# Edge attributes transposed once ahead of three graph layers, in a four-stage graph network on one NeuronCore

## The chip, the core and the metric

The kernel runs on 1 core of one Trainium2 chip. The metric is the device time of one execution in microseconds (us). The five engines are named as the profile names them: PE is TensorE's matmul side and PEld its weight load, DVE is VectorE, ACT is ScalarE, POOL is GpSimd, SP is SyncE, which here only issues DMAs. A name with q behind it (SPq, PEq) is an engine's sequencer, the part that waits for semaphores and hands out instructions.

## The reference, cut to what matters

There are 3125 nodes with 128 features and 100000 edges, sorted by their target node `dst`. Four graph layers follow one another, each with a residual and a layer norm: a transformer convolution, a mean aggregation, a GINE-like network of three rounds, and an attention layer. The change lies in the third:

```
h  = x @ W_enc + b_enc
ea = edge_attr @ W_ee + b_ee              # 16 attributes an edge -> 128
for i in range(3):
    m    = relu(h[src] + ea) * edge_weight
    aggr = segment_sum(m, dst)
    z    = (1 + eps[i]) * h + aggr
    z    = relu(batchnorm(z @ W1[i] + b1[i]))
    h    = relu(z @ W2[i] + b2[i])
```

`ea` is the same in all three rounds. It isn't kept (100000 x 128 floats): each round forms it again from the 16 attributes.

## The kernel before, in words

Every stage of the program is a block: each engine has its own list of instructions, ordered against the others by semaphores alone, and all engines meet at a barrier at the block's end. Behind each block POOL clears the block's semaphores (`fresh` returns them, `retire` clears them), and then starts on its own work in the next one.

The GINE part is made of one block `gine_prep`, and then three times the blocks `gine_edges` and `gine_nodes`.

Edges lie "naturally": partition p holds edges p*784 to p*784+783, 784 a partition (J). `ea_nat` is the tile of all attributes, 128 partitions x 784*16 floats, loaded in `gine_prep` (line 1151). A unit is 8 edges of each partition (UNIT), so there are 98 units (UNITS), and unit j's attributes are the 128 columns `ea_nat[:, j*P:(j+1)*P]`.

`gine_edges` works through the units in order:

- POOL gathers the source rows h[src], 8 indirect DMAs a unit (line 1241), into a ring of 6 buffers `got`. It may be 6 units ahead of DVE's add (semaphore `z_done`).
- PE transposes unit j's attributes into one of two banks of PSUM (`turn`, line 1274), ACT copies them into one of three small tiles `ea_T` (line 1264), and PE multiplies this by `w_blocks`, a block form of W_ee, in two products of 512 columns each (line 1281), into one of three pairs of banks, `msg`. A pair comes free when the scan three units back is done (`run_done`). PE turns unit j+2 behind the products of unit j.
- DVE adds the gathered rows to `msg` (line 1307; it waits for the gathers and the products), carries the last sum of the unit before in (line 1294), applies relu and the edge weight (line 1313), and forms running sums by a scan (line 1301). The scan of unit j-1 stands behind the relu of unit j.
- ACT also spreads the scan's 0/1 factors (line 1266) and copies the sums into row order (line 1258).
- SP stores the rows, 512 KB a unit, to `run_tab` (line 1249).

`gine_nodes` gathers the last running sum of each node (line 1358), runs the two dense layers with transposes in between, and stores the new h to `h_tab`, from which the next round's gathers read.

`gine_prep` loads indices, weights and attributes through SP's queue and adds the edge bias to h and stores that to `h_tab`; DVE and PE meanwhile derive the flags of the sorted segments. SP's end of the block waits for the stores of h_tab, for the small weights, and for the attributes. `node_linear` runs ahead of it.

Of the kernel before, what the change touches and what calls it, by code (L numbers as in the profile page):

```python
# [17 lines left out]
ALU = mybir.AluOpType  # L18
# [3 lines left out]
P = 128  # L22
N = 3125
E = 100000
D = 128
# [49 lines left out]
def later(eng, sem, value):  # L75

    if not isinstance(value, int) or value > 0:
        eng.wait_ge(sem, value)


def build(nc, a, out):
    ctx = ExitStack()
    with ctx:
# [10 lines left out]
        ident, shift_in, shift_back, upper, ones = (sb(n, P) for n in ("ident", "shift_in", "shift_back", "upper", "ones"))  # L94
# [12 lines left out]
        psum = ctx.enter_context(nc.psum_tensor("psum", [P, 8 * 512], F32))  # L107
        bank = [psum[:, i * 512:(i + 1) * 512] for i in range(8)]
# [9 lines left out]
        def fresh(ph, *names):  # L118

            count[0] += 1  # L120
            sems = [nc.alloc_semaphore(f"{n}_{count[0]}") for n in names]

            def retire():
                for s in sems:
                    nc.gpsimd.sem_clear(s)
                    nc.release_semaphore(s)
            ph.callback(retire)
            return sems
# [53 lines left out]
        ring, prod, pv = area(38000 - 4096, 4096), area(38000, 1024), area(39024, 1024)  # L182
# [916 lines left out]
        weight_nat, same_nat = area(o + J, J), area(o + 2 * J, J)  # L1099
# [22 lines left out]

        UNIT = 8
        UNITS = J // UNIT

        def gine_prep():

            with ExitStack() as ph:
                cleared, idx_in, ea_in, w_in, step, to_pe, from_pe, h_ready, tab_out = fresh(
                    ph, "cleared", "idx_in", "ea_in", "w_in", "gine_prep", "to_pe", "from_pe", "h_ready", "tab_out")  # L1130
                colB, row0 = small[:, 700:708], small[:, 710:711]
# [3 lines left out]
                with nc.Block() as block:  # L1135
# [23 lines left out]
                    @block.tensor  # L1159
                    def _(pe):  # L1160
                        pe.wait_ge(to_pe, 1)
                        nc.tensor.matmul(bank[0][:, 0:1], shift_in[:, :], vn1_nat[:, J - 1:J], start=True, stop=True).then_inc(from_pe, 1)
                        pe.wait_ge(to_pe, 2)
                        nc.tensor.matmul(bank[1][:, 0:1], shift_back[:, :], same_nat[:, 0:1], start=True, stop=True)
                        nc.tensor.matmul(bank[2][:, 0:1], shift_in[:, :], fs_nat[:, J - 1:J], start=True, stop=True).then_inc(from_pe, 1)
                        pe.wait_ge(to_pe, 3)
                        for k in range(2):
                            ins_ = nc.tensor.matmul(bank[4 + k][:, 0:P], srows[:, k * P:(k + 1) * P], ident[:, :], start=True, stop=True)
                        ins_.then_inc(from_pe, 1)
                        nc.tensor.matmul(bank[6][:, 0:1], upper[:, :], in_all[:, 0:1], start=True, stop=True).then_inc(from_pe, 1)  # L1170

                    @block.vector
                    def _(dve):
# [43 lines left out]
                        link(nc.vector.tensor_scalar(last_idx[:, :], before, float(ROWS_NAT), None, ALU.add))  # L1217


        RING, DEEP, ROWS = 6, 3, 4  # L1220

        def gine_edges():

            with ExitStack() as ph:
                slot_in = dma_sems(*[f"slot{k}" for k in range(RING)])
                run_out = dma_sems(*[f"run_out{k}" for k in range(ROWS)])
                tr_done, copied, spread, mm_done, z_done, m_done, carried, run_done, row_done = fresh(
                    ph, "tr_done", "copied", "spread", "mm_done", "z_done", "m_done", "carried", "run_done", "row_done")
                got = [area(k * UNIT * D, UNIT * D) for k in range(RING)]
                sums_ft = [area(6400 + k * UNIT * D, UNIT * D) for k in range(DEEP)]  # L1230
                inner_x = [area(40048 + k * UNIT * D // 2, UNIT * D // 2).bitcast(BF) for k in range(DEEP)]
                rows_out = [t[:, k * UNIT * D:(k + 1) * UNIT * D] for t in (run, ring) for k in range(2)]
                ea_T = [ring[:, 2 * UNIT * D + k * P:2 * UNIT * D + (k + 1) * P] for k in range(DEEP)]
                msg = [psum[:, k * UNIT * D:(k + 1) * UNIT * D] for k in range(DEEP)]
                with nc.Block() as block:
                    @block.gpsimd
                    def _(pool):
# [15 lines left out]
                    @block.scalar  # L1253
                    def _(act):
                        def rows(j):
                            act.wait_ge(run_done, j + 1)
                            later(act, run_out[j % ROWS], 16 * (j // ROWS))
                            nc.scalar.copy(rows_out[j % ROWS].rearrange("p (t f) -> p f t", f=D), sums_ft[j % DEEP].rearrange("p (f t) -> p f t", t=UNIT)).then_inc(row_done, 1)  # L1258

                        for j in range(UNITS + 2):  # L1260
                            if j < UNITS:
                                act.wait_ge(tr_done, j + 1)
                                later(act, mm_done, j - DEEP + 1)
                                nc.scalar.copy(ea_T[j % DEEP], bank[6 + j % 2][:, 0:P]).then_inc(copied, 1)  # L1264
                                later(act, run_done, j - DEEP + 1)
                                nc.scalar.copy(inner_x[j % DEEP].rearrange("p (f t) -> p f t", t=UNIT), inner[:, UNIT * j:UNIT * (j + 1)].unsqueeze(1).to_broadcast([P, D, UNIT])).then_inc(spread, 1)  # L1266
                            if j > 1:
                                rows(j - 2)

                    @block.tensor  # L1270
                    def _(pe):
                        def turn(j):
                            later(pe, copied, j - 1)
                            nc.tensor.transpose(bank[6 + j % 2][:, 0:P], ea_nat[:, j * P:(j + 1) * P], ident[:, :]).then_inc(tr_done, 1)
                        turn(0)
                        turn(1)
                        for j in range(UNITS):
                            pe.wait_ge(copied, j + 1)
                            later(pe, run_done, j - DEEP + 1)
                            for k in range(2):  # L1280
                                ins_ = nc.tensor.matmul(bank[2 * (j % DEEP) + k][:, :], ea_T[j % DEEP], w_blocks[:, k * 512:(k + 1) * 512], start=True, stop=True)  # L1281
                            ins_.then_inc(mm_done, 1)
                            if j + 2 < UNITS:
                                turn(j + 2)

                    @block.vector
                    def _(dve):
                        by_feature = lambda t: t.rearrange("p (f t) -> p f t", t=UNIT)

                        def carry_in(j):  # L1290
                            dve.wait_ge(m_done, j + 1)
                            if j > 0:
                                dve.wait_ge(run_done, j)
                                nc.vector.scalar_tensor_tensor(msg[j % DEEP][:, ::UNIT], sums_ft[(j - 1) % DEEP][:, UNIT - 1::UNIT], same_nat[:, UNIT * j:UNIT * j + 1],
                                                               msg[j % DEEP][:, ::UNIT], ALU.mult, ALU.add).then_inc(carried, 1)

                        def sums(j):
                            later(dve, carried, j)
                            dve.wait_ge(spread, j + 1)
                            later(dve, row_done, j - DEEP + 1)  # L1300
                            nc.vector.tensor_tensor_scan(sums_ft[j % DEEP], inner_x[j % DEEP], msg[j % DEEP], 0.0, ALU.mult, ALU.add).then_inc(run_done, 1)  # L1301

                        for j in range(UNITS + 1):
                            if j < UNITS:
                                dve.wait_ge(slot_in[j % RING], 16 * UNIT * (j // RING + 1))
                                dve.wait_ge(mm_done, j + 1)
                                nc.vector.tensor_tensor(by_feature(msg[j % DEEP]), by_feature(msg[j % DEEP]),  # L1307
                                                        got[j % RING].rearrange("p (t f) -> p f t", f=D), ALU.add).then_inc(z_done, 1)
                            if j > 0:
                                carry_in(j - 1)  # L1310
                            if j < UNITS:
                                dve.wait_ge(z_done, j + 1)
                                nc.vector.scalar_tensor_tensor(by_feature(msg[j % DEEP]), by_feature(msg[j % DEEP]), 0.0,  # L1313
                                                               weight_nat[:, UNIT * j:UNIT * (j + 1)].unsqueeze(1).to_broadcast([P, D, UNIT]), ALU.max, ALU.mult).then_inc(m_done, 1)
                            if j > 0:
                                sums(j - 1)
# [392 lines left out]
```

## Time and profile before

| | us |
|---|---|
| median of 3 runs (lowest, highest) | 6584.64 (6583.74, 6596.83) |
| the profiled execution | 6589.41 |
| its span, first to last instruction | 6587.7 |
| GINE part: first load of `gine_prep` to the end of the third `gine_nodes` | 2934.6 to 6141.0 |
| busy in the span: PE / PEld / DVE / ACT / POOL | 3332.1 / 2046.6 / 4171.2 / 1504.4 / 4147.1 |
| mean granted TensorE clock | 0.672 of full speed |

The span is that of the profiled execution; what lies around it is 1.7 us. Positions are given in us from the span's start.

### The profile page before, as it was taken

To read this page: it belongs to the slowest core of one execution; us is meant where nothing else is said; L and a number is where in the kernel's file an instruction comes from. 1 tells how busy PE (TensorE), PEld (TensorE's weight loads), DVE (VectorE), ACT (ScalarE), POOL (GpSimd) and SP (SyncE) were. 2 spreads that over 40 slices of the span, in tenths; PEclk is the share of its full clock that TensorE was granted. 3 is DMA by queue.
4 is the path that set the end of the run, shared out by engine and by line. 5 is a ranking of instruction groups with operands and counts; after the bars stand their busy time and mean duration, and the time that the engine had idled before them with its cause. 6 is when DMAs were issued, how large, how long until landed. Compare 5 with 4: busy or idle time off the path is not lost. (4 is left out here: it accounts for less than half of the span.)

```text
span 6587.7 us, 52760 instructions
## 1 busy us (share of the span) xinstructions
PE 3332.1 (51%) x13794; PEld 2046.6 (31%) x13796; DVE 4171.2 (63%) x5389; ACT 1504.4 (23%) x3071; POOL 4147.1 (63%) x4239
## 2 busy tenths in 40 slices
PE   3477777746777776553333333333333333333263
PEld 2355655534555555231111111111112111111231
DVE  5577777766777777554555554555554555555597
ACT  0122222201222221002323232232322232322121
POOL 0477777727777775116777775777775777776220
PEclk7677777776777777775565656656665566665686
DMA  0476666627666664543333332333332333333241
GB/s 21 140 206 194 198 195 195 188 75 205 199 197 197 194 195 121 211 131 100 107 104 104 106 104 82 104 106 104 103 107 82 100 107 103 107 103 102 112 159 60
DMA packets 539815, 878.22 MB, mean 133 GB/s; under 512 B 85125, under 2 KB 382577, under 8 KB 531358
## 3 DMA queue, kind: packets, MB, share of 16 engines
q0 software_dynamic: 167968, 479.61, 25.3%
q1 hardware_dynamic: 371576, 395.35, 18.6%
q8 instruction: 127, 2.08, 0.1%
q14 instruction: 144, 1.18, 0.1%
HBM read 553.95 MB, written 320.67 MB: 133 GB/s over the span
## 5 line engine op out<-in xcount | busy, mean ns | idle before, releaser
L1241 POOL DMA_INDIRECT big<-h_tab,big x2352 | 2224.6, 946 | 815.1 <-issue 815.1
L1281 PE MATMUL psum<-big 128*128 128x512 f32 x1176 | 1085.6, 1078 | 1786.3 <-ACT big L1264 1785.9
L635 POOL DMA_INDIRECT big<-kv_tab,big x1664 | 1648.5, 991 | 533.5 <-issue 497.7
L1307 DVE TENSOR_TENSOR psum<-psum,big 128x1024 f32<-128x1024 f32 x294 | 555.5, 1890 | 1366.2 <-DMA big<-h_tab,big 1366.2
L1281 PEld LDWEIGHTS psum<-big 128*128 128x128 f32 x1176 | 343.1, 322 | 2364.1 <-ACT big L1264 2059.8
L1258 ACT COPY big<-big 128x1024 f32<-128x1024 f32 x294 | 563.4, 1916 | 2102.6 <-DVE big L1301 2102.6
L764 PE MATMUL psum<-big 128*128 128x136 f32 x3328 | 706.6, 364 | 502.3 <-DVE big L822 316.9
L764 PEld LDWEIGHTS psum<-big 128*128 128x128 f32 x3328 | 606.7, 256 | 599.1 <-issue 570.6
L674 ACT COPY big<-psum 125x128 f32<-125x128 f32 x1408 | 376.5, 267 | 1485.8 <-PE psum L720 1415.4
L1301 DVE TENSOR_TENSOR_SCAN big<-big,psum 128x1024 f32<-128x1024 bf16 x294 | 669.0, 2276 | 0.1
L712 PE MATMUL psum<-big 128*128 x4992 | 580.7, 264 | 105.8 <-DVE big L793 105.7
L720 PE MATMUL psum<-big 128*128 128x128 bf16 x1408 | 567.3, 403 | 100.2 <-ACT big L674 52.3
L809 DVE TENSOR_TENSOR big<-psum,big 128x512 f32<-128x512 f32 x416 | 286.7, 689 | 418.4 <-DMA big<-kv_tab,big 376.3
L712 PEld LDWEIGHTS psum<-big 128*128 128x128 bf16 x4992 | 444.6, 116 | 194.8 <-issue 111.5
L1499 POOL DMA_INDIRECT big<-snap_tab,small x60 | 129.9, 2164 | 429.9 <-PE psum L1538 270.3
L1313 DVE SCALAR_TENSOR_TENSOR psum<-psum,big 128x1024 f32<-128x1024 f32 x294 | 359.3, 1222 | 0.4
L845 DVE SCALAR_TENSOR_TENSOR big<-big,psum 128x136 f32<-128x136 f32 x832 | 292.5, 352 | 50.8 <-PE psum L764 6.5
L1266 ACT CAST big<-big 128x1024 bf16<-128x1024 f32 x294 | 304.1, 1034 | 0.0
L822 DVE TENSOR_TENSOR big<-big,small 128x512 f32<-128x512 f32 x416 | 286.2, 688 | 0.0
L814 DVE TENSOR_TENSOR big<-big 128x512 f32<-128x512 f32 x416 | 284.8, 685 | 0.0
L819 DVE TENSOR_REDUCE big<-big 128x32 f32<-128x512 f32 x416 | 282.4, 679 | 0.7
L720 PEld LDWEIGHTS psum<-big 128*128 128x128 bf16 x1408 | 209.0, 148 | 208.4 <-issue 160.0
(389 smaller groups left out, 3295.7 us busy)
## 6 DMA issues: line engine op xcount, KB each, us to landing
run_tab<-big SPq DMA_DIRECT2D x294, 512.0 KB, 2.8
snap_tab<-big SPq DMA_DIRECT2D x176, 448.0 KB
item_tab<-big SPq DMA_DIRECT2D x208, 272.0 KB, 3.9
big<-loc_tab SPq DMA_DIRECT2D x104, 512.0 KB, 4.6
big<-h_tab,big POOLq DMA_INDIRECT x2352, 2.5
big<-kv_tab,big POOLq DMA_INDIRECT x1664, 3.4
snap_tab<-big SPq DMA_DIRECT2D x176, 52.0 KB
kv_tab<-big SPq DMA_DIRECT2D x10, 640.0 KB, 2.9
```

The source lines that it names most:

```text
L635: nc.gpsimd.indirect_dma_start(out=kv[:, b % SLOTS, k, :], out_offset=None, in_=kv_tab, in_offset=bass.IndirectOffsetOnAxis(ap=src_item[:, ...
L674: nc.scalar.copy(snaps[0:125, n % 16 * P:(n % 16 + 1) * P], bank[7][0:125, 0:P]).then_inc(snapped, 1)
L712: ins_ = nc.tensor.matmul(bank[b % 2][:, k * P:(k + 1) * P], hot_T[b // 4 % 2][:, (b % 4 * 4 + k) * P:(b % 4 * 4 + k + 1) * P], q3[:, j * ...
L720: nc.tensor.matmul(bank[7][:, 0:P], key_hot[n // 8 % 2][:, n % 8::8], lo_hot[n // 8 % 2][:, n % 8::8], start=first_c + n == 0, stop=True, ...
L764: ins_ = nc.tensor.matmul(region(2 * b + i), hot[b % 2][:, k * P:(k + 1) * P], va[b % 2][:, k, :], start=s == 0, stop=s == 1)
L1241: nc.gpsimd.indirect_dma_start(out=got[j % RING][:, k * D:(k + 1) * D], out_offset=None, in_=h_tab, in_offset=bass.IndirectOffsetOnAxis(ap ...
L1258: nc.scalar.copy(rows_out[j % ROWS].rearrange("p (t f) -> p f t", f=D), sums_ft[j % DEEP].rearrange("p (f t) -> p f t", t=UNIT)).then_inc( ...
L1266: nc.scalar.copy(inner_x[j % DEEP].rearrange("p (f t) -> p f t", t=UNIT), inner[:, UNIT * j:UNIT * (j + 1)].unsqueeze(1).to_broadcast([P, ...
L1281: ins_ = nc.tensor.matmul(bank[2 * (j % DEEP) + k][:, :], ea_T[j % DEEP], w_blocks[:, k * 512:(k + 1) * 512], start=True, stop=True)
L1301: nc.vector.tensor_tensor_scan(sums_ft[j % DEEP], inner_x[j % DEEP], msg[j % DEEP], 0.0, ALU.mult, ALU.add).then_inc(run_done, 1)
L1307: nc.vector.tensor_tensor(by_feature(msg[j % DEEP]), by_feature(msg[j % DEEP]), got[j % RING].rearrange("p (t f) -> p f t", f=D), ALU.add) ...
L1313: nc.vector.scalar_tensor_tensor(by_feature(msg[j % DEEP]), by_feature(msg[j % DEEP]), 0.0, weight_nat[:, UNIT * j:UNIT * (j + 1)].unsquee ...
```

## The change

- In `gine_prep`, PE transposes all 98 units behind its other work there, four units into one bank (`TURNS`: 24 groups of four and one of two), turn about in banks 3 and 7; ACT copies each group back over the same columns of `ea_nat` in one instruction. Both are new instructions in that block, and two new semaphores order them. PE waits for the attributes' load first.
- In `gine_edges`, the transposes, the copies into `ea_T` and their two semaphores are gone. The products take `ea_nat` as their stationary operand directly.
- The two banks that the transposes used become a fourth pair for `msg` (`AHEAD` = 4). The sums and the spread factors keep three buffers (`DEEP`).

```diff
+        TURNS = [(j, min(j + 4, UNITS)) for j in range(0, UNITS, 4)]
         def gine_prep():
+                ea_turned, ea_back = fresh(ph, "ea_turned", "ea_back")
...
                     @block.tensor
+                        pe.wait_ge(ea_in, 16 * 3)
+                        pe.wait_ge(cleared, 7)
+                        for n, (lo, hi) in enumerate(TURNS):
+                            later(pe, ea_back, n - 1)
+                            for j in range(lo, hi):
+                                ins_ = nc.tensor.transpose(bank[3 + 4 * (n % 2)][:, (j - lo) * P:(j - lo + 1) * P], ea_nat[:, j * P:(j + 1) * P], ident[:, :])
+                            ins_.then_inc(ea_turned, 1)
+
+                    @block.scalar
+                    def _(act):
+                        for n, (lo, hi) in enumerate(TURNS):
+                            act.wait_ge(ea_turned, n + 1)
+                            nc.scalar.copy(ea_nat[:, lo * P:hi * P], bank[3 + 4 * (n % 2)][:, 0:(hi - lo) * P]).then_inc(ea_back, 1)
...
-        RING, DEEP, ROWS = 6, 3, 4
+        RING, DEEP, ROWS, AHEAD = 6, 3, 4, 4
         def gine_edges():
-                msg = [psum[:, k * UNIT * D:(k + 1) * UNIT * D] for k in range(DEEP)]
+                msg = [psum[:, k * UNIT * D:(k + 1) * UNIT * D] for k in range(AHEAD)]
...
                     @block.scalar
-                                act.wait_ge(tr_done, j + 1)
-                                later(act, mm_done, j - DEEP + 1)
-                                nc.scalar.copy(ea_T[j % DEEP], bank[6 + j % 2][:, 0:P]).then_inc(copied, 1)
...
                     @block.tensor
-                        def turn(j):
-                            later(pe, copied, j - 1)
-                            nc.tensor.transpose(bank[6 + j % 2][:, 0:P], ea_nat[:, j * P:(j + 1) * P], ident[:, :]).then_inc(tr_done, 1)
-                        turn(0)
-                        turn(1)
                         for j in range(UNITS):
-                            pe.wait_ge(copied, j + 1)
-                            later(pe, run_done, j - DEEP + 1)
+                            later(pe, run_done, j - AHEAD + 1)
                             for k in range(2):
-                                ins_ = nc.tensor.matmul(bank[2 * (j % DEEP) + k][:, :], ea_T[j % DEEP], w_blocks[:, k * 512:(k + 1) * 512], start=True, stop=True)
+                                ins_ = nc.tensor.matmul(bank[2 * (j % AHEAD) + k][:, :], ea_nat[:, j * P:(j + 1) * P], w_blocks[:, k * 512:(k + 1) * 512], start=True, stop=True)
                             ins_.then_inc(mm_done, 1)
-                            if j + 2 < UNITS:
-                                turn(j + 2)
```

On DVE only the index of `msg` changes, from `j % DEEP` to `j % AHEAD`.

## Rows read from the trace of the kernel before

**Rows 1.** The page's costliest groups: busy, mean ns | idle before, and its releaser.

```profile
L1241 POOL DMA_INDIRECT big<-h_tab,big x2352 | 2224.6, 946 | 815.1 <-issue 815.1
L1307 DVE TENSOR_TENSOR psum<-psum,big 128x1024 f32<-128x1024 f32 x294 | 555.5, 1890 | 1366.2 <-DMA big<-h_tab,big 1366.2
```

**Rows 2.** Line 1241 in the first edge layer: ns min/median/max, first and last start.

```profile
L1241 POOL DMA_INDIRECT big<-h_tab,big x784: 941/947/962, 2981.9 to 3961.3; - x196
```

**Rows 3.** Timeline, some two units of the first edge layer: start, duration, [idle before <-releaser].

```profile
3311.13 3.68 PE L1281 MATMUL psum<-big 128*128 128x512 f32 x4 [5.16 <-ACT big L1264]
...
3314.30 1.88 DVE L1307 TENSOR_TENSOR psum<-psum,big 128x1024 f32<-128x1024 f32 x1 [5.28 <-DMA big<-h_tab,big]
...
3323.49 1.90 DVE L1307 TENSOR_TENSOR psum<-psum,big 128x1024 f32<-128x1024 f32 x1 [3.64 <-DMA big<-h_tab,big]
```

**Rows 4.** Groups by line over the whole span: the work that the change takes out.

```profile
L1274 PE MATMUL psum<-ident,big 128*128 128x128 f32 x294 | 110.5, 378 | 31.0 <-PEq L1135 22.6 <-PEq L1337 8.4
L1264 ACT COPY big<-psum 128x128 f32<-128x128 f32 x294 | 86.1, 293 | 79.5 <-PE psum L1274 79.5
```

**Rows 5.** Line 1358, POOL's gathers of the first node stage: the same columns.

```profile
L1358 POOL DMA_INDIRECT big<-run_tab,last_idx x25: 943/947/982, 3984.5 to 4014.6; - x25
```

**Rows 6.** Timeline, end of `gine_prep` and start of the first edge layer.

```profile
2957.63 0.43 PE L1170 MATMUL psum<-small,upper 128*128 128x1 f32 x2
...
2980.67 0.29 PEld L1274 LDWEIGHTS psum<-ident,big 128*128 128x128 f32 x2 [22.70 <-issue]
...
2981.94 0.96 POOL L1241 DMA_INDIRECT big<-h_tab,big  x1 [56.65 <-issue]
```

**Rows 7.** SP's queue by line at the end of `gine_prep`: ns, first and last start.

```profile
L1157 SPq EVENT_SEMAPHORE  x1: 28/28/28, 2976.5 to 2976.5; - x1
L1135 SPq COMPARE_BRANCH  x1: 33/33/33, 2980.3 to 2980.3; - x1
```

**Rows 8.** A window at the end of `gine_prep`: us, busy of five engines, PEclk, DMA share, GB/s.

```profile
2971.00:2972.00 1.00, 0.00 (x0) 0.00 (x0) 0.00 (x0) 0.00 (x0) 0.00 (x0) 0.50 0.01 3
```

**Rows 9.** Timeline of `node_linear` before `gine_prep`, second step: five transposes and their copies.

```profile
2908.86 1.08 PEld L1075 LDWEIGHTS psum<-ident,big 128*128 128x128 f32 x5
2909.07 1.27 PE L1075 MATMUL psum<-ident,big 128*128 128x128 f32 x5
2910.46 0.59 ACT L1061 COPY big<-psum 128x512 f32<-128x512 f32 x1 [3.11 <-PE psum L1075]
2910.95 0.27 ACT L1062 COPY big<-psum 128x128 f32<-128x128 f32 x1
...
2911.34 2.21 PEld L1082 LDWEIGHTS psum<-wgt,big 128*128 128x128 f32 x10 [1.39 <-issue]
```

**Rows 10.** The same timeline, the fourth step.

```profile
2917.43 0.77 PE L1075 MATMUL psum<-ident,big 128*128 128x128 f32 x5
2918.31 0.59 ACT L1061 COPY big<-psum 128x512 f32<-128x512 f32 x1 [1.91 <-PE psum L1075]
```

**Rows 11.** Line 1075 in that block: ns min/median/max, first and last start.

```profile
L1075 PE MATMUL psum<-ident,big x25: 272/421/475, 2904.6 to 2921.2; 128*128 128x128 f32 x25
```

**Rows 12.** Windows, PE alone: us, busy (instructions), PEclk, DMA share, GB/s.

```profile
2904.60:2910.00 5.40, 4.55 (x20) 0.50 0.00 0
2910.00:2916.00 6.00, 4.01 (x18) 0.57 0.00 0
2916.00:2924.00 8.00, 5.83 (x40) 1.00 0.00 0
2934.00:2980.00 46.00, 3.04 (x12) 0.50 0.85 204
...
2984.00:2988.00 4.00, 4.00 (x9) 0.64 0.20 51
```

**Rows 13.** SP's queue at the barriers around the three node stages (before, behind).

```profile
L1235 SPq EVENT_SEMAPHORE  x3: 17/17/17, 3977.2 to 6086.9; - x3
...
L1337 SPq EVENT_SEMAPHORE  x3: 17/17/17, 4033.6 to 6141.0; - x3
```

More of the change, by code:

```diff
@@ L1226, in gine_edges @@
                 run_out = dma_sems(*[f"run_out{k}" for k in range(ROWS)])
-                tr_done, copied, spread, mm_done, z_done, m_done, carried, run_done, row_done = fresh(
-                    ph, "tr_done", "copied", "spread", "mm_done", "z_done", "m_done", "carried", "run_done", "row_done")
+                spread, mm_done, z_done, m_done, carried, run_done, row_done = fresh(
+                    ph, "spread", "mm_done", "z_done", "m_done", "carried", "run_done", "row_done")
                 got = [area(k * UNIT * D, UNIT * D) for k in range(RING)]
@@ L1232, in gine_edges @@
                 rows_out = [t[:, k * UNIT * D:(k + 1) * UNIT * D] for t in (run, ring) for k in range(2)]
-                ea_T = [ring[:, 2 * UNIT * D + k * P:2 * UNIT * D + (k + 1) * P] for k in range(DEEP)]
-                msg = [psum[:, k * UNIT * D:(k + 1) * UNIT * D] for k in range(DEEP)]
+                msg = [psum[:, k * UNIT * D:(k + 1) * UNIT * D] for k in range(AHEAD)]
                 with nc.Block() as block:
@@ L1293, in carry_in @@
                                 dve.wait_ge(run_done, j)
-                                nc.vector.scalar_tensor_tensor(msg[j % DEEP][:, ::UNIT], sums_ft[(j - 1) % DEEP][:, UNIT - 1::UNIT], same_nat[:, UNIT * j:UNIT * j + 1],
-                                                               msg[j % DEEP][:, ::UNIT], ALU.mult, ALU.add).then_inc(carried, 1)
+                                nc.vector.scalar_tensor_tensor(msg[j % AHEAD][:, ::UNIT], sums_ft[(j - 1) % DEEP][:, UNIT - 1::UNIT], same_nat[:, UNIT * j:UNIT * j + 1],
+                                                               msg[j % AHEAD][:, ::UNIT], ALU.mult, ALU.add).then_inc(carried, 1)
                         def sums(j):
@@ L1300, in sums @@
                             later(dve, row_done, j - DEEP + 1)
-                            nc.vector.tensor_tensor_scan(sums_ft[j % DEEP], inner_x[j % DEEP], msg[j % DEEP], 0.0, ALU.mult, ALU.add).then_inc(run_done, 1)
+                            nc.vector.tensor_tensor_scan(sums_ft[j % DEEP], inner_x[j % DEEP], msg[j % AHEAD], 0.0, ALU.mult, ALU.add).then_inc(run_done, 1)
                         for j in range(UNITS + 1):
@@ L1306, in _ @@
                                 dve.wait_ge(mm_done, j + 1)
-                                nc.vector.tensor_tensor(by_feature(msg[j % DEEP]), by_feature(msg[j % DEEP]),
+                                nc.vector.tensor_tensor(by_feature(msg[j % AHEAD]), by_feature(msg[j % AHEAD]),
                                                         got[j % RING].rearrange("p (t f) -> p f t", f=D), ALU.add).then_inc(z_done, 1)
@@ L1312, in _ @@
                                 dve.wait_ge(z_done, j + 1)
[L1313 removed]
+                                nc.vector.scalar_tensor_tensor(by_feature(msg[j % AHEAD]), by_feature(msg[j % AHEAD]), 0.0,
                                                                weight_nat[:, UNIT * j:UNIT * (j + 1)].unsqueeze(1).to_broadcast([P, D, UNIT]), ALU.max, ALU.mult).then_inc(m_done, 1)
```

## The prediction

> **What bounds the kernel now.** I read the page's groups first, since they say what ended each engine's idle time. The add at line 1307 waits 1366.2 us in its 294 turns, 4.6 us a unit, all of it put down to the gathers of h_tab [rows 1]. Then the gathers themselves: in the first edge layer 784 of them start between 2981.9 and 3961.3, which is 979.4 / 783 = 1.251 us apiece, and none of POOL's idle time there is put down to another engine, only to "issue" [rows 1, 2]. So an edge layer lasts as long as POOL needs for 784 gathers, some 980 us three times over, and a unit lasts 8 x 1.251 = 10.0 us. The reader is to see that POOL starts a gather the moment it can, and everyone else is behind it.
>
> Next the timeline, for how late the products are that the change hastens. The products started at 3311.13 and ran 3.68 us, to 3314.8. They start once ACT has copied the attributes for them. They aren't those of the add at 3314.30, which begins before they end; they belong to the add of 3323.49 at the earliest, 8.7 us later, and that add waited for its gathers [rows 3]. The products have most of a unit in hand.
>
> Last the end of `gine_prep`, which the change makes longer. PE is done there at 2957.63 + 0.43 = 2958.1 and idles until its first work of the edge layer at 2980.67 [rows 6]. SP's two rows say what is waited for: the attributes' load, until 2976.5, and the stores of h_tab, until 2980.3, when the block ends [rows 7]. The first gather starts at 2981.94 [rows 6].
>
> **What is removed.** From the edge layers go 294 transposes (110.5 us of PE) and 294 copies (86.1 us of ACT) [rows 4]. I put both at nothing. The cover is POOL's chain of gathers, 10.0 us a unit. PE's share of a unit is 3.68 us of products and 0.38 us of transpose, and of ACT's the change takes 0.29 us [rows 3, 4]. Were the gathers free, DVE would be next, with 10.0 - 4.6 = 5.4 us of work a unit, and PE's 4.1 us would still lie beside it. The fourth pair of banks lets PE run further ahead; since the products already lie a unit ahead of need, that is worth nothing either. The first unit of a layer gains nothing too: its add waits for eight gathers, 7 x 1.251 = 8.8 us of issue alone from 2981.94, while PE is at work from 2980.67 [rows 6].
>
> **What is added, and where.** In `gine_prep` come 98 transposes and 25 copies back, in groups of four, on two banks in turn; no DMA is added or moved. PE's new wait stands behind everything else it does in the block (done at 2958.1), so nobody is queued behind it but these transposes, and nobody waits for those but ACT, which had nothing to do there, and the block's end. Idle time of some 20 us lies there, but most of it can't be used: the transposes can't begin before the attributes have landed.
>
> The start: 2976.5, when SP's wait for the attributes ended [rows 7]. A bound from below: the DMA engines' share is 0.01 between 2971.0 and 2972.0, so they have all but stopped there, and the load may have been in by 2971.0 [rows 8]. I take 2976.5, because a row names it.
>
> A group: the nearest rows are five transposes into PSUM and ACT's copy of 512 columns, in `node_linear`. At half clock the weight load starts at 2908.86 and the copy at 2910.46, 1.60 us for five. One transpose lasts 0.42 us, five 1.27 us, so one more costs (1.27 - 0.42) / 4 = 0.21 us, and four with hand-off cost 1.39 us. The copy takes 0.59 us, and the hand-off back to PE 0.12 us (2910.95 + 0.27 to 2911.34) [rows 9, 11]. A bank is thus busy for 1.39 + 0.59 + 0.12 = 2.10 us a group; with two banks a group comes every 1.05 us. PE alone needs 4 x 0.21 = 0.85 us, so the ping-pong sets the pace. The 25th group follows twelve such rounds of the first bank: 12 x 2.10 + 0.96 for two transposes + 0.37 for half a copy (between the 0.27 and the 0.59 us of 128 and 512 columns) = 26.5 us. At full clock five transposes are handed over in 2918.31 - 2917.43 = 0.88 us, and one more costs (0.77 - 0.27) / 4 = 0.125 us [rows 10, 11], so a bank's round is 0.76 + 0.59 + 0.12 = 1.47 us, and the whole 12 x 1.47 + 1.0 = 18.6 us.
>
> The clock: it is granted at 0.50 through the end of `gine_prep`, where PE is busy for 3.04 us of 46. In `node_linear` it rises from 0.50, the lower of its two levels (1.2 GHz), to 1.00 (2.4 GHz) at about 2915.2, 10.6 us after PE's start (a mean of 0.57 over 2910 to 2916 puts it there), with PE busy some 75% of that time; in the first edge layer at about 2986.9, 6.2 us after PE's start, with PE all but full [rows 12]. The new stretch keeps PE busy 0.85 / 1.05 = 81%, so `node_linear` is the nearer row: 10.6 us at half clock, and the remaining 15.9 us shrink by 18.6 / 26.5 = 0.70 to 11.2 us, 21.8 us in all.
>
> Both of those stretches mix plain products in among the transposes; no row shows a long run of transposes alone starting at half clock. The Trainium skill's page "TensorE: Matmul & The Clock Gate", section "Part 4: PE-mode transpose", says that transposes don't count as activity for the clock, which stays low under them. By that rule the stretch takes 26.5 us, not 21.8 us; by the rows of `node_linear` it is 21.8 us. No row here decides it, and it is a rival below.
>
> The end of the block moves from 2980.3 to 2976.5 + 21.8 = 2998.3, by **+18.0 us**, and with it POOL's first gather and all behind it. The stores of h_tab land under the transposes, as before.
>
> Two semaphores more are cleared by POOL behind `gine_prep`, two fewer behind each `gine_edges`. POOL's first gather starts 1.27 us after PE's first work behind the nine clears of `gine_prep` [rows 6]; no row here prices a clear by itself, so I bound it by 1.27 / 9 = 0.14 us. One block with two more and three with two fewer come to at most -0.6 us and at least 0; I take -0.3 us.
>
> One unknown is outside the change's reach and still counts. The node stages use PE heavily and start from a clock that depends on what went before: the first lasts 3977.2 to 4033.6, 56.4 us, and the third 6086.9 to 6141.0, 54.1 us, for nearly the same work [rows 13]. I allow 2 us either way for it.
>
> **The sum.** +18.0 - 0.3 = +17.7 us on the profiled execution of 6589.4 us, which gives 6607.1 us. That execution lies 4.8 us above the median of the runs, 6584.6 us; I put the difference on the median: 6584.6 + 17.7 = 6602.3 us, +0.27%. A change under 0.2%, 13.2 us, can't be told from none here.
>
> **The rivals.**
>
> *The clock stays low under the transposes*, as it did through `gine_prep` until then [rows 12]: 26.5 us from 2976.5 is 3003.0, +22.7 us at the block's end, 6607 us. For it: the clock rose only in stretches that had products too. The page named above would have it so as well. Against it: 81% busy is more than `node_linear` had when its clock rose. Chance 0.30.
>
> *The load is in early and the clock rises at once.* 2971.0 + 18.6 = 2989.6, +9.3 us, 6594 us, which would count as no change. For it: the quiet microsecond at 2971 [rows 8]. Against it: SP's wait at 2976.5, and half clock until then. Chance 0.12.
>
> *The two banks don't overlap*, because a hand-off costs more with both engines on one tile: 25 rounds of 2.10 us are 52.5 us, +48.7 us, 6633 us. It decides from a hand-off of about a microsecond up, and 0.12 us is what was read [rows 9]. Chance 0.07.
>
> *Faster: the gathers speed up* when PE and ACT do less beside them. The place is the 1.251 us between gathers; the price is 2352 x 10 ns = 23.5 us for each 10 ns. From 7.5 ns the added block is paid back, and from 13.1 ns ((17.7 + 13.2) / 2352) the kernel is faster by 0.2%. Against it: in the node stage, with no transposes of attributes and no copies of them running, POOL's 25 gathers start from 3984.5 to 4014.6, 30.1 / 24 = 1.25 us apart [rows 5], the same. Chance 0.06; that the add waits for products rather than gathers would also need [rows 3] to be wrong.
>
> My forecast, a longer `gine_prep` with the clock rising on the way, has the remaining 0.45.
>
> **From there to the numbers.** Slower by over 0.2%: the forecast, the low clock and the missing overlap, 0.45 + 0.30 + 0.07 = 0.82. Within 0.2%: 0.12. Faster: 0.06. The range takes in the forecast, the low clock and the early load with the 2 us of the node stages: 6594 - 2 = 6592 us below; above, 6607 + 2 and another 8 us for rounds that take some 0.6 us longer than the rows of `node_linear` say (12.5 rounds one behind the other), 6617 us. Outside it remain the missing overlap and the faster case, 0.13.
>
> **What the profile after would show.** Right: some 98 transposes and 25 copies of 512 columns between about 2976 and 2998, a group each 0.75 to 1.05 us; the first gather 18 us later than 2981.94; the gathers still 1.251 us apart, with the add still waiting for them nearly all of 1366 us; ACT's line of `ea_T` copies gone and nothing shorter for it. Whether the granted clock rises in that stretch tells the forecast from the first rival; when the first transpose starts tells the second. Wrong: gathers closer together than 1.24 us, an edge layer shorter than 979 us from first to last gather, a stretch of transposes much over 27 us, or POOL idle for something other than "issue".

## The result, and the profile after

The kernel after takes 6600.97 us (median of 19 runs, 6596.72 to 6614.22), the kernel before 6591.87 us (19 runs on the same chips, 6580.46 to 6598.41). The ratio is 1.0018, with a 95% interval of 1.0011 to 1.0024: slower by 7 to 16 us, 12 us in the middle; the two medians lie 9.1 us apart. The profiled execution after took 6604.98 us, 15.6 us more than the one of before.

First the page's groups of the kernel after, which answer to [rows 1] (line 1255 is the gather, 1310 the add, 1286 the products), and the gathers of its first edge layer by line, as in [rows 2].

```profile
L1255 POOL DMA_INDIRECT big<-h_tab,big x2352 | 2224.6, 946 | 826.8 <-issue 826.8
L1286 PE MATMUL psum<-big 128*128 128x512 f32 x1176 | 1078.4, 1073 | 1822.5 <-DVE big L1304 1812.8
L1310 DVE TENSOR_TENSOR psum<-psum,big 128x1024 f32<-128x1024 f32 x294 | 552.0, 1877 | 1384.2 <-DMA big<-h_tab,big 1384.2
```

```profile
L1255 POOL DMA_INDIRECT big<-h_tab,big x784: 941/947/962, 2998.0 to 3977.3; - x196
```

The gathers are unmoved: 2224.6 us busy to the tenth, 979.3 us from the first to the last of the layer against 979.4, and POOL idle for "issue" alone. The add waits for them and for nothing else, 1384.2 us. What did move is PE's wait. Before, the products waited for ACT's copies, as their group of before shows:

```profile
L1281 PE MATMUL psum<-big 128*128 128x512 f32 x1176 | 1085.6, 1078 | 1786.3 <-ACT big L1264 1785.9
```

Now they wait for DVE's scan (line 1304), which empties their banks. PE runs as far ahead as its four pairs allow and then stands still. Two windows of 60 units each, from the middle of the first layer, say what the change frees; the first fence is of before, the second of after (columns as in [rows 8]).

```profile
3300.00:3900.00 600.00, 234.16 (x300) 84.12 (x300) 333.10 (x240) 177.51 (x180) 453.64 (x481) 0.59 0.34 105
```

```profile
3316.00:3916.00 600.00, 223.83 (x240) 70.34 (x240) 332.37 (x240) 167.49 (x120) 453.66 (x481) 0.58 0.34 105
```

PE loses 60 instructions and 10.3 us, ACT 60 instructions and 10.0 us; POOL makes 481 starts in 600 us either way. Next the timeline of the kernel after around the end of `gine_prep`, which answers to [rows 6], and SP's queue there, for [rows 7].

```profile
2959.33 0.43 PE L1172 MATMUL psum<-small,upper 128*128 128x1 f32 x2
...
2978.54 1.57 PEld L1178 LDWEIGHTS psum<-ident,big 128*128 128x128 f32 x8 [18.87 <-DMA big<-in_edge_attr]
2978.54 17.34 PE L1178 MATMUL psum<-ident,big 128*128 128x128 f32 x98 [18.78 <-DMA big<-in_edge_attr]
2979.69 0.59 ACT L1185 COPY big<-psum 128x512 f32<-128x512 f32 x1 [55.43 <-PE psum L1178]
2980.33 1.57 PEld L1178 LDWEIGHTS psum<-ident,big 128*128 128x128 f32 x8 [0.22 <-ACT big L1185]
...
2981.48 14.88 ACT L1185 COPY big<-psum 128x512 f32<-128x512 f32 x23 [0.35 <-PE psum L1178]
2982.12 0.42 PEld L1178 LDWEIGHTS psum<-ident,big 128*128 128x128 f32 x4 [0.22 <-ACT big L1185]
2982.82 0.42 PEld L1178 LDWEIGHTS psum<-ident,big 128*128 128x128 f32 x4 [0.28 <-ACT big L1185]
2983.46 0.42 PEld L1178 LDWEIGHTS psum<-ident,big 128*128 128x128 f32 x4 [0.21 <-ACT big L1185]
...
2995.44 0.20 PEld L1178 LDWEIGHTS psum<-ident,big 128*128 128x128 f32 x2 [0.21 <-ACT big L1185]
...
2996.64 0.30 PEld L1286 LDWEIGHTS psum<-big 128*128 128x128 f32 x2 [1.00 <-issue]
...
2997.98 0.96 POOL L1255 DMA_INDIRECT big<-h_tab,big  x1 [70.80 <-issue]
```

```profile
L1137 SPq COMPARE_BRANCH  x1: 33/33/33, 2982.3 to 2982.3; - x1
L1137 SPq EVENT_SEMAPHORE  x1: 17/17/17, 2996.6 to 2996.6; - x1
```

All of this execution runs late from before `gine_prep` on, by 1.9 us at the block's start (the barriers' rows there say 2926.5 and, before, 2924.6) and by 1.7 us at the pair of products before the wait (2959.33, in [rows 6] 2957.63); nothing up to there was touched, and I take 1.7 us off. The transposes start at 2978.54 - 1.7 = 2976.8. SP has done its own work at 2982.3 (2980.3 in [rows 7], and the drift), and then waits for the block's last copy until 2996.6: 14.3 us. The first gather starts 16.0 us later than in [rows 6], 14.3 us without the drift.

The lengths of the blocks, each the difference of two barriers' rows like those of [rows 13], in us; the rows have one decimal, so a length is good to 0.1 us:

| | `node_linear` | `gine_prep` | three edge layers | three node stages |
|---|---|---|---|---|
| before | 24.6 | 56.0 | 996.6, 997.2, 997.3 | 56.4, 58.8, 54.1 |
| after | 24.9 | 70.1 | 996.6, 997.1, 997.0 | 57.0, 56.3, 55.9 |

Of the 15.6 us of the profiled pair 1.9 lie ahead of `gine_prep` and 14.1 in it; the edge layers give back 0.4 us in sum and the node stages 0.1 (169.3 against 169.2), both within the rounding of their rows. Last, the windows over the new stretch, against [rows 12] (all five engines, then PEclk, DMA share, GB/s).

```profile
2978.50:2980.00 1.50, 1.46 (x7) 1.46 (x8) 0.00 (x0) 0.31 (x1) 0.00 (x0) 0.50 0.45 178
2980.00:2981.00 1.00, 1.00 (x6) 0.78 (x5) 0.00 (x0) 0.73 (x2) 0.00 (x0) 0.50 0.17 69
2981.00:2982.00 1.00, 1.00 (x7) 0.75 (x5) 0.00 (x0) 0.65 (x2) 0.00 (x0) 0.57 0.06 23
2982.00:2983.00 1.00, 0.95 (x8) 0.60 (x7) 0.00 (x0) 0.83 (x3) 0.00 (x0) 1.00 0.00 0
2990.00:2996.00 6.00, 5.69 (x36) 3.55 (x34) 0.00 (x0) 5.25 (x11) 0.00 (x0) 1.00 0.00 0
```

The granted clock goes from 0.50 (1.2 GHz) to 1.00 (2.4 GHz) at about 2981.9 (a mean of 0.57 over the microsecond from 2981 puts it there), 3.3 us after the first transpose, and stays up to the end.

### The profile page after: what moved, and what is told of

Read it like the earlier page. It is cut to its first block and busy times, and to the rows that moved or that the text cites. A ratio compares the mean times of both kernels' runs of the same rounds, so it can differ in the third digit from the quotient of the medians.

```text
span 6603.2 us, 51528 instructions
## 1 busy us (share of the span) xinstructions
PE 3289.3 (50%) x13600; PEld 1986.8 (30%) x13600; DVE 4167.1 (63%) x5389; ACT 1469.3 (22%) x2802; POOL 4145.1 (63%) x4239
## 5 line engine op out<-in xcount | busy, mean ns | idle before, releaser
L1255 POOL DMA_INDIRECT big<-h_tab,big x2352 | 2224.6, 946 | 826.8 <-issue 826.8
L1310 DVE TENSOR_TENSOR psum<-psum,big 128x1024 f32<-128x1024 f32 x294 | 552.0, 1877 | 1384.2 <-DMA big<-h_tab,big 1384.2
```

What stands on the lines that cost most here:

```text
L1255: nc.gpsimd.indirect_dma_start(out=got[j % RING][:, k * D:(k + 1) * D], out_offset=None, in_=h_tab, in_offset=bass.IndirectOffsetOnAxis(ap ...
L1310: nc.vector.tensor_tensor(by_feature(msg[j % AHEAD]), by_feature(msg[j % AHEAD]), got[j % RING].rearrange("p (t f) -> p f t", f=D), ALU.ad ...
```

## The experiments

The theory to be tried: the change costs the stretch of transposes that lies open at the end of `gine_prep`, and nothing else, since the gathers bound the edge layers. The rivals: part of the difference comes from the edge layers (the products' new operand, the fourth pair, slower or faster gathers), or the stretch costs by something other than lying open. Kernels that ran on the same chip share their runs of the kernel before.

### Each half alone: a_prep_only, b_edges_only, c_three_pairs

`a_prep_only` has the new block, its copies going to a scratch area, with the edge layers of before; the one line that differs from the block of after:

```diff
-  nc.scalar.copy(ea_nat[:, lo * P:hi * P], bank[3 + 4 * (n % 2)][:, 0:(hi - lo) * P]).then_inc(ea_back, 1)
+  nc.scalar.copy(area(512 * (n % 2), (hi - lo) * P), bank[3 + 4 * (n % 2)][:, 0:(hi - lo) * P]).then_inc(ea_back, 1)
```

> The added block alone: the 98 transposes and 25 copies run in gine_prep, their copies go to scratch columns that nobody reads, and the edge layers are those of the kernel before. Theory 1 (the whole change is the stretch that lies open at the end of gine_prep; the edge layers give nothing): +14.3 us, as in the profile after, so +12 to +16 us, 1.0018 to 1.0025; first gather some 14 us later against the end of node_linear. Theory 2 (the edge layers give back some 5 us, which is why the runs show +9 to +12 us and the profile's prep +14.3): this kernel is slower than the full change by those 5 us, +17 us or more.

`b_edges_only` has the `gine_prep` of before and the edge layers of after; of their diff this is the line of the products.

```diff
-  ins_ = nc.tensor.matmul(bank[2 * (j % DEEP) + k][:, :], ea_T[j % DEEP], w_blocks[:, k * 512:(k + 1) * 512], start=True, stop=True)
+  ins_ = nc.tensor.matmul(bank[2 * (j % AHEAD) + k][:, :], ea_nat[:, j * P:(j + 1) * P], w_blocks[:, k * 512:(k + 1) * 512], start=True, stop=True)
```

> The edge part alone: nothing is transposed anywhere, so the products read untransposed attributes and their numbers aren't the reference's; the edge layers otherwise have the form after the change, with four pairs of banks and without the 294 transposes and 294 copies. Theory 1: no difference, 0 within 3 us, the gathers 1.251 us apart as before and each layer 979.3 us from first to last gather. Theory 2: -5 us or more, ratio below 0.9993.

`c_three_pairs` is the kernel after with the pairs of before.

```diff
-        RING, DEEP, ROWS, AHEAD = 6, 3, 4, 4
+        RING, DEEP, ROWS, AHEAD = 6, 3, 4, 3
```

> The changed kernel with three pairs of banks instead of four. Theory 1: the same as the change, +9 to +14 us against before, since the products have most of a unit in hand with either. If the fourth pair is worth something in the edge layers: slower than the change, an edge layer longer than 979.3 us from first to last gather.

Measured on one chip, against 6579.55 us for the kernel before: a 6597.07 us, ratio 1.0023 (1.0014 to 1.0032); b 6582.02 us, 1.0003 (0.9994 to 1.0012); c 6598.20 us, 1.0029 (1.0019 to 1.0038). `gine_prep` lasted 69.8, 55.4 and 69.8 us. The three edge layers together took 2985.3, 2985.9 and 2985.3 us, the same to 0.6 us with and without transposes, and with three pairs or four. `gine_prep` is longer by the same 14.4 us in a and in c, so the new block alone costs what the whole change costs; the whole of what it takes out of the edge layers is worth nothing measurable; so is the fourth pair.

The times alone wouldn't have decided it. By the medians a is 17.5 us slower, which touches the 17 us that I had named as the mark of theory 2, and c 18.7 us, above the 9 to 14 us that I had put; the intervals are 9 to 21 us and 12 to 25 us. It is the lengths of the edge layers that rule theory 2 out. Where the 3 or 4 us above 14.4 come from, if they are real, isn't shown.

In a the windows over the stretch show the clock once more (columns as above).

```profile
2975.70:2977.70 2.00, 1.97 (x9) 1.74 (x10) 0.00 (x0) 0.59 (x1) 0.00 (x0) 0.50 0.49 195
2977.70:2979.70 2.00, 2.00 (x11) 1.64 (x11) 0.00 (x0) 1.34 (x3) 0.00 (x0) 0.50 0.11 44
2979.70:2993.00 13.30, 13.09 (x82) 8.37 (x80) 0.00 (x0) 11.71 (x21) 0.00 (x0) 1.00 0.00 0
```

Transposes start here at 2975.7 and run at half clock for 4.0 us, then at full clock to their end.

The gathers of b's first layer, by line, are these:

```profile
L1241 POOL DMA_INDIRECT big<-h_tab,big x784: 940/944/958, 2991.0 to 3968.4; - x196
```

977.4 us here against 979.4 in [rows 2]. a and c, on the same chip, have layers as short as b's, so that isn't the edit; it goes with the chip. Lengths from one chip are compared below, and where they aren't, the text says so.

### The stretch by itself: d_four_banks

The kernel after with four banks for the transposes, ACT and DVE copying them back in turn.

```diff
+                turn_bank = lambda n: bank[(3, 0, 7, 1)[n % 4]]
...
-                            later(pe, ea_back, n - 1)
+                            later(pe, (back_act, back_dve)[n % 2], n // 2 - 1)
...
                     @block.scalar
+                            if n % 2 == 0:
+                                act.wait_ge(ea_turned, n + 1)
+                                nc.scalar.copy(ea_nat[:, lo * P:hi * P], turn_bank(n)[:, 0:(hi - lo) * P]).then_inc(back_act, 1)
...
                     @block.vector
+                            if n % 2 == 1:
+                                dve.wait_ge(ea_turned, n + 1)
+                                nc.vector.tensor_copy(ea_nat[:, lo * P:hi * P], turn_bank(n)[:, 0:(hi - lo) * P]).then_inc(back_dve, 1)
```

> The changed kernel with the stretch in gine_prep on four banks, copies by ACT and VectorE in turn (VectorE is idle there). If the round of a bank (transposes, hand-off, copy, hand-off: 1.33 us for two groups) sets the pace: a group every 0.45 to 0.5 us instead of 0.67, the stretch 12 to 13.5 us instead of 17.8, the kernel 4 to 6 us faster than the change. If PE itself or the clock sets the pace: still 17 to 18 us.

Measured on the chip of a to c: 6592.01 us, 1.0020 (1.0010 to 1.0029), 6.2 us under c. `gine_prep` lasts 64.9 us, 4.9 under c's 69.8. The timeline:

```profile
2977.38 12.88 PE L1179 MATMUL psum<-ident,big 128*128 128x128 f32 x98 [18.03 <-DMA big<-in_edge_attr]
...
2983.53 0.59 ACT L1187 COPY big<-psum 128x512 f32<-128x512 f32 x1 [0.29 <-PE psum L1179]
2983.96 0.69 DVE L1238 COPY big<-psum 128x512 f32<-128x512 f32 x1 [0.18 <-PE psum L1179]
2984.40 0.59 ACT L1187 COPY big<-psum 128x512 f32<-128x512 f32 x1 [0.29 <-PE psum L1179]
```

98 transposes in 12.88 us rather than 17.34; ACT starts a copy every 0.87 us, so two groups take 0.87 us, not the 1.33 us of after (ten rounds from 2982.12 to 2995.44). The block gets shorter by about what the stretch does (4.9 and 4.5 us); the times of c and d alone, whose intervals overlap, couldn't tell that. What is left of the stretch still costs, with an interval above 1: the edge layers earn nothing later to set against it.

### The stretch under cover: e_early_before, f_early_after

The load of the attributes is issued two blocks earlier, in the layer norm ahead of `node_linear`; e is the kernel before with that, f the kernel after with that and with its transposes first in `gine_prep`.

```diff
         def node_math(body, roots, ahead=False):
+                    if ahead:
+                        @block.gpsimd
+                        def _(pool):
+                            nc.gpsimd.memset(ea_nat[96:P, JTAIL * EA:], 0.0).then_inc(tail_clear, 1)
+
+                        @block.sync
+                        def _(sp):
+                            sp.wait_ge(tail_clear, 1)
+                            for to, of in natural_parts(ea_nat, a["edge_attr"].rearrange("e c -> (e c)"), EA):
+                                sp.dma_start(to, of).then_inc(ea_in, 16)
...
         def gine_prep():
-                        for to, of in natural_parts(ea_nat, a["edge_attr"].rearrange("e c -> (e c)"), EA):
-                            sp.dma_start(to, of).then_inc(ea_in, 16)
```

> The kernel before with the attributes' load moved two blocks ahead, into the layer norm before node_linear, where no DMA runs (the memset of the tile's tail goes to GpSimd). If the end of gine_prep is set by that load: the block ends with VectorE's chain or the stores of h_tab, some 20 us earlier against its start (2960 instead of 2980, and the index loads start up to 5 us sooner because the 4.75 us memset is gone), so 19 to 26 us faster than before, 0.996 to 0.997. If the stores of h_tab need that time anyway: no difference.

> The changed kernel with the same early load, and the transposes ahead of PE's other work in gine_prep, where PE waits for the index loads. Theory 1: the transposes (17.8 us) lie beside VectorE's memsets, the index loads and the wait for them, and cost at most 4 us; equal to the kernel before with the early load within 3 us, and 15 to 26 us faster than before. Theory 2 (the edge layers give back some 5 us): faster than that kernel by 5 us. A rival: the transposes push back PE's small steps in VectorE's chain, 5 to 10 us slower than that kernel.

Measured against 6578.13 us for the kernel before on that chip: e 6570.91 us, 0.9985 (0.9976 to 0.9994), f 6564.45 us, 0.9980 (0.9971 to 0.9989). `gine_prep` falls to 30.1 and 29.6 us: the transposes are free in f, as expected. f's median lies 6.5 us under e's, more than the 3 us that I had put and enough for theory 2; but the intervals overlap, and the edge layers of the two take 2990.5 (e) and 2990.8 us (f), so the layers gave nothing back. Both gained less, though, than the 0.996 to 0.997 that I had put down, for `node_linear` grew to 34.7 and 35.5 us; together the two blocks are 15.8 and 15.5 us shorter than in the trace of before (e's time fell by 7 us, with an interval up to 16). The timeline of e, SP's issues and PE's first work, and behind it the same last issue and PE's first work in before:

```profile
2888.19 1.10 SPq L1020 DMA_DIRECT2D big<-in_edge_attr  x3
...
2907.20 0.43 SPq L1054 DMA_DIRECT2D epsb<-in_L_eps  x1
...
2921.71 0.93 PEld L1087 LDWEIGHTS psum<-ident,big 128*128 128x128 f32 x5 [40.17 <-DMA epsb<-in_L_eps]
```

```profile
2901.37 0.43 SPq L1042 DMA_DIRECT2D epsb<-in_L_eps  x1
...
2904.61 0.93 PEld L1075 LDWEIGHTS psum<-ident,big 128*128 128x128 f32 x5 [28.89 <-DMA epsb<-in_L_eps]
```

The last of `node_linear`'s four small loads is issued at 2907.20 behind the attributes in the same queue, and PE gets it 14.5 us later; in before, with no load ahead of the four, 3.2 us later.

### In the other order: i_order_before, j_order_after

As e and f, with those four loads issued in the same earlier block, ahead of the attributes.

```diff
+                            for dst, src in ahead:
+                                sp.dma_start(dst, src).then_inc(enc_in, 16)
                             for to, of in natural_parts(ea_nat, a["edge_attr"].rearrange("e c -> (e c)"), EA):
                                 sp.dma_start(to, of).then_inc(ea_in, 16)
```

> The kernel before with the attributes' load in the layer norm ahead of node_linear, now behind node_linear's four small weight loads, which go out first in that block. In the first form of the early load those weights stood behind the attributes in SP's queue, and node_linear lasted 34.7 us instead of 24.6. Expected: node_linear 20 to 25 us, gine_prep 30 us instead of 56, so 24 to 31 us faster than before, 0.9953 to 0.9964. If the attributes then delay something else on the queue (the index loads), the gain stays near the first form's 10 us.

> The changed kernel with the same order of loads, and the transposes ahead of PE's other work in gine_prep. Theory 1 (the change costs what lies open of the transposes and nothing else, and gives nothing in the edge layers): equal to the kernel before with the same loads within 3 us; 23 to 31 us faster than before, and so faster than both kernels. Theory 2 (the edge layers give back some 5 us): faster than that kernel by 5 us, 0.945 us in a thousand more. Rival: the 17.3 us of transposes delay PE's first small step in VectorE's chain (16.7 us behind the block's start) by more than 1 or 2 us: slower by that.

Measured against 6581.81 us on that chip: i 6553.09 us, 0.9958 (0.9945 to 0.9972); j 6554.37 us, 0.9961 (0.9948 to 0.9975). `node_linear` lasts 22.2 us in both, `gine_prep` 30.3 in i and 30.0 in j. Both beat both kernels, and there is nothing between them. The timeline of j, PE alone:

```profile
2920.61 1.06 PE L1179 MATMUL psum<-ident,big 128*128 128x128 f32 x8 [0.76 <-PEq L1052]
...
2936.58 0.44 PE L1179 MATMUL psum<-ident,big 128*128 128x128 f32 x2 [0.19 <-ACT big L1196]
2937.78 0.38 PE L1182 MATMUL psum<-big,shift_in 128*128 128x1 f32 x2 [0.76 <-DVEq L1213]
...
2950.64 9.30 PE L1296 MATMUL psum<-big 128*128 128x512 f32 x16 [3.15 <-PEq L1151]
```

All 98 are done before PE's first small step of the block is asked for by DVE (line 1213), at 2937.78. With that cover the added block costs nothing, and the edge layers (995.3 and 995.2 us for the last) still give nothing for it. Against the trace of the kernel before, which is from another chip, i's two blocks are 80.6 - 52.5 = 28.1 us shorter, and its time is 28.7 us less: the gain is the loads', none of it the transposes'. i moves the four small loads ahead of the attributes and into the earlier block at once; which of the two frees `node_linear` isn't separated.

### Where the edge layers would pay: g_half_before, h_half_after

g is the kernel before and h the kernel after, with four gathers a unit.

```diff
-                            for k in range(UNIT):
+                            for k in range(UNIT // 2):
...
-                                dve.wait_ge(slot_in[j % RING], 16 * UNIT * (j // RING + 1))
+                                dve.wait_ge(slot_in[j % RING], 16 * UNIT // 2 * (j // RING + 1))
```

> The kernel before with 4 of the 8 gathers of each unit left out (the other rows are stale, so the numbers aren't the reference's). If POOL's gathers set an edge layer: a unit falls from 10.0 us to the next limit, 6 to 6.6 us (VectorE's 5.8 us, or the chain scan, row copy, copy of the attributes, products, add); 294 x 3.4 to 4 us = 1000 to 1180 us less. If something else sets it: far less.

> The changed kernel with the same 4 gathers of each unit left out. With the gathers out of the way the chain through three pairs of banks is the limit before, and the change should pay here: a unit at VectorE's 5.8 to 5.9 us, 0.3 to 0.7 us a unit less than the kernel before with the same gathers left out, 90 to 200 us in all less the 14 us in gine_prep. If PE and ACT are beside the point even here: 14 us slower than that kernel.

Measured on one chip: g 5304.89 us, h 5266.91 us, ratios to the kernel before 0.8061 (0.8048 to 0.8073) and 0.8006 (0.7994 to 0.8019), so h is 38.0 us under g. h's edge layers take 1655.9 us in all, g's 1712.8, 56.9 us more; h's `gine_prep` is 71.2 us against 54.5. Both expectations missed: a unit takes 5.8 us in g, where I had put 6 to 6.6, and 0.19 us less in h, where I had put 0.3 to 0.7. The groups by line of g, then of h:

```profile
L1241 POOL DMA_INDIRECT big<-h_tab,big x1176 | 1112.1, 946 | 569.1 <-issue 398.2 <-DVE psum L1307 170.9
L1307 DVE TENSOR_TENSOR psum<-psum,big 128x1024 f32<-128x1024 f32 x294 | 553.5, 1883 | 103.5 <-DMA big<-h_tab,big 53.6 <-PE psum L1281 49.3 <-issue 0.3
```

```profile
L1255 POOL DMA_INDIRECT big<-h_tab,big x1176 | 1109.4, 943 | 533.5 <-issue 423.5 <-DVE psum L1310 110.0
L1310 DVE TENSOR_TENSOR psum<-psum,big 128x1024 f32<-128x1024 f32 x294 | 554.0, 1884 | 70.3 <-DMA big<-h_tab,big 70.3
```

With half the gathers the add of before waits 49.3 us for the products (line 1281), and POOL waits 170.9 us for the add to free its buffers. In h the wait for the products is gone and POOL's wait shrinks to 110.0 us. So what the change does to the edge layers is worth 57 us in a kernel with half the gathers; whether the transposes taken out earn it or the fourth pair does, no run separates. In this kernel the add's whole wait is for gathers, and both are worth nothing.

## Why the prediction was right, point by point

**What bounds the kernel.** Right. The gathers didn't move, and POOL's idle time stayed "issue"; b and c show that neither the missing transposes nor the fourth pair is worth anything here. One side remark was wrong: with the gathers free, PE's 4.1 us were to lie beside DVE's work. In g, with half of them, the add of before waits 49.3 us for the products all the same. I take the cause to be the chain that they form with ACT's copies and three pairs of banks; that is argued, not shown.

**The start.** 2976.5 was read from SP's wait, 2976.8 was measured less the drift. The quiet microsecond of [rows 8] was not the end of the load, and the third case (load early, clock up at once) falls with it. That the block's length then goes through to the end of the kernel is shown by the barriers (14.1 us of the 15.6), by a, and by j the other way round: where the stretch lies under cover, nothing of it is left.

**The stretch.** Here is the term that was mis-sized: 17.8 us (2978.54 to the last copy's end at 2996.36) where 21.8 were put. Two things make the 4.0 us. A round of both banks took 1.79 us at half clock (2978.54 to 2980.33, 2980.33 to 2982.12) and 1.33 us at full clock, not 2.10 and 1.47: at half clock the four transposes were handed over in 1.15 us rather than 1.39, and PE was back 0.05 us after the copy rather than 0.12. And the clock rose after 3.3 us, not after 10.6. With the measured rounds and the rise that I assumed, the stretch would be 10.6 us at half clock, 5.9 rounds, then 6.1 rounds of 1.33 us and 0.92 us from the last weight load (2995.44) to the end: 19.6 us. The rounds were thus worth 2.2 us and the clock 1.8. The open part came to 14.1 us, not 18.0.

The rounds were a misreading, for the rows of before had them. I took the second step of `node_linear` [rows 9] and counted from its weight load at 2908.86, which ran ahead of the transposes, while PE was still at the products of the first step; the transposes themselves start at 2909.07. The first step, where PE comes from a wait, is the like of the new stretch (PE's weight load of this step is in the lines of before shown with e):

```profile
2904.61 1.33 PE L1075 MATMUL psum<-ident,big 128*128 128x128 f32 x5 [28.70 <-DMA epsb<-in_L_eps]
2905.97 0.59 ACT L1061 COPY big<-psum 128x512 f32<-128x512 f32 x1 [5.19 <-PE psum L1075]
2906.45 0.27 ACT L1062 COPY big<-psum 128x128 f32<-128x128 f32 x1
...
2906.78 2.21 PEld L1082 LDWEIGHTS psum<-wgt,big 128*128 128x128 f32 x10 [1.25 <-ACT big L1062]
```

Five are handed over in 2905.97 - 2904.61 = 1.36 us, so four in 1.36 - 0.21 = 1.15 us, and PE is back 2906.78 - 2906.72 = 0.06 us after the copy: a round of 1.15 + 0.59 + 0.06 = 1.80 us, and 1.79 were measured.

**The clock, and the rival that it stays low.** That rival is refuted: after and a both show it rise to 1.00 in a stretch of transposes alone, and stay there. The rule from the Trainium skill's page "TensorE: Matmul & The Clock Gate", section "Part 4: PE-mode transpose", by which a transpose doesn't count as activity for the clock, is not what these runs measure, and the measurement decides. I had taken the row with transposes and products mixed, 10.6 us, as the nearest; [rows 12] also had 6.2 us for a PE all but full, and the new stretch kept PE full at half clock (1.46 of 1.50 us, then 1.00 of 1.00), where I had put 81%. When the rise comes differs from run to run of the same stretch: 3.7 us after its start in c, 4.1 in d, and 6.2 in h, whose windows are these (the transposes start at 2978.20; columns as above).

```profile
2978.20:2984.20 6.00, 6.00 (x27) 5.05 (x28) 0.00 (x0) 3.34 (x6) 0.00 (x0) 0.50 0.10 41
2984.50:2996.00 11.50, 9.86 (x70) 7.12 (x70) 0.00 (x0) 9.35 (x18) 0.00 (x0) 1.00 0.00 0
```

So 6.2 us was the better row, and that after had only 3.3 was in part luck. Why it differs, no run here tells.

**The banks' overlap, and faster gathers.** Neither came: two groups in 1.33 us mean that one bank's copy lies under the other's transposes, and the gathers are at 1.251 us as before.

**The small terms.** The semaphore clears can hardly be seen: with two more of them the first gather starts 1.34 us after PE's first work of the layer (2996.64 to 2997.98), in [rows 6] 1.27 us after it. The node stages scatter by up to 2.5 us each and cancel in the sum.

**The sum.** +17.7 us was forecast and +15.6 us measured on the profiled pair, 1.9 us of it ahead of the new block; by the ratio it is +12 us, 7 to 16. The median of after, 6600.97 us, lies 1.3 us from the 6602.3 forecast, closer than the working deserves, and that is luck: the terms ran 3.9 us too high, and the kernel before, on which they were put, is 6591.9 us over 19 runs, not the 6584.6 of three. The two errors work against each other. The slowdown of 0.18% lies just under the bound of 0.2% that I had set, with an interval across it: its sign is sure, on which side of the bound it falls is not.

## What to carry to other kernels

The work saved beside the engine that sets the pace earned nothing here, 294 transposes and copies of it, and the block that saves it was paid in full where it lay open; so ask of a hoisted step first what covers it in its new place, and when its inputs are there. The wait of the instruction that joins the two streams (here the add) says in one row which of them would pay: as long as it waits for gathers alone, the products can't. Moving a load ahead can be worth more than the compute it was moved for, but what is queued behind it on the same queue must be looked at too. And a hand-off is to be priced from a step whose engine comes from a wait, as the new one's will.

## What the runs showed of the hardware

- A run of fp32 transposes alone raised TensorE's granted clock from 0.50 to 1.00 after 3.3 us (after), 4.0 (a), 3.7 (c), 4.1 (d) and 6.2 us (h), and held it up for the remaining 14 us of after. In j, where the clock was up already, it stayed at 1.00 through all 98.
- Four fp32 128x128 transposes were handed to ACT in 1.15 us at half clock, ACT's copy of 128x512 took 0.59 us, and PE's next weight load started 0.05 us behind it (after); two such groups on two banks took 1.79 us at half clock and 1.33 us at full clock, and on four banks with ACT and DVE copying in turn 0.87 us at full clock (d).
- Small loads issued behind a large one in the same queue landed late: `node_linear` waited for them until 14.5 us after the last one's issue, against 3.2 us with nothing ahead of them, and grew by 10 us (e against before); issued ahead of it and a block earlier, they cost it nothing (i, 22.2 us against 24.6).
- The same 784 gathers took 979.4 us from first to last in the trace of before and 977.4 on the chip of a to d, which over three layers is 6 us: as much as half of the effect studied here.
